# Relational graph layers: one stage closes a layer and makes the next layer's sources, its pieces dealt out between typed rows

## What was changed

`relational_turn(g, layer)` takes the place of the close of layer - 1 (for layers 1 and 2) and of the sources of the layer. The three calls become turn 0, edges 0, turn 1, edges 1, turn 2, edges 2 and a close that is now for the last layer alone. Within a turn every engine's program is unrolled. All that step n needs before its typed rows (close, gate, flip, z, self-loop, scores, and the clearing of its part of `acc`) is cut into seven slots; step 0 runs them all ahead, and the slots of step t + 1 run one at a time behind the typed rows of the seven bins of step t. `curT` and `zrow` have two buffers, part of them in the idle `edge_score`. The copy of the step's tiles into `cur`, or `rel`, is gone: TensorE flips straight from `x`, `h` or `acc`. The clearing of the whole of `acc` at the start (L252) becomes one clear of the z columns per step.

```diff
@@ attention_sources: the branch for the relational layers goes @@
-def attention_sources(g, name, inp, w_z, flip_w, w_src, w_dst, layer=None):
+def attention_sources(g, name, inp, w_z, flip_w, w_src, w_dst):
...
+def relational_turn(g, layer):
+
+    a, nc = g.a, g.nc
+    close, gated = layer > 0, layer == 1
+    with Pass(g, f"turn0{layer}") as p:
+        w_z, w_loop, b_rel = p.buffer("w_z", (P, D)), p.buffer("w_loop", (P, D)), p.buffer("b_rel", (P, D))
+        asrc, adst, w_rel = p.buffer("asrc", (P, D)), p.buffer("adst", (P, D)), p.buffer("w_rel", (P, RELS, D))
+        prod, er, half_row = p.buffer("prod"), p.buffer("er", (P, NB, HEADS)), RELS // 2 * (D + ZW)
+        room = g.edge_score[:, :, :].rearrange("p t h -> p (t h)")
+        curT = [room[:, s * NB * D:(s + 1) * NB * D].rearrange("p (b c) -> p b c", c=D) for s in range(2)]
+        zrow = [room[:, 2 * NB * D:2 * NB * D + NB * ZW].rearrange("p (b c) -> p b c", c=ZW), p.buffer("zrow", (P, NB, ZW))[:, :, :]]
+
+        idle = (g.x if layer else g.h)[:, :, :].rearrange("p b c -> p (b c)")
+        typed = [idle[:, n * half_row:(n + 1) * half_row] for n in range(3)]
+        typed.append(p.buffer("typed_rows3", (P, half_row))[:, :])
+        typed = [tile.rearrange("p (r c) -> p r c", c=D + ZW) for tile in typed]
+        if close:
+            w_fuse, b_gat, b_fuse = p.buffer("w_fuse", (P, 2, D)), p.buffer("b_gat", (P, D)), p.buffer("b_fuse", (P, D))
+            gat, hc, relT, gatT = p.buffer("gat"), p.buffer("hc"), p.buffer("relT"), p.buffer("gatT")
+            denom = p.buffer("denom", (P, NB, HEADS))
+        if gated:
+            w_gate, b_gate, w_tw = p.buffer("w_gate", (P, D)), p.buffer("b_gate", (P, D)), p.buffer("w_tw", (P, D))
+            gin = p.buffer("gin")
+        (loaded, flipped, kept, z_made, z_kept, loop_made, loop_kept, rows_ready, dst_kept, chain) = (
+            p.semaphore(n) for n in ("weights_in", "flipped", "kept", "z_made", "z_kept", "loop_made", "loop_kept",
+                                     "rows_ready", "dst_kept", "chain"))
+        rel_made, even_kept, odd_kept = p.semaphore("rel_made"), p.semaphore("even_kept"), p.semaphore("odd_kept")
+        even_read, odd_read = p.semaphore("even_read"), p.semaphore("odd_read")
+        even_out = [p.semaphore(f"even_out{s}") for s in range(2)]
+        odd_out = [p.semaphore(f"odd_out{s}") for s in range(2)]
+        if close:
+            gat_ready, fuse_made, hc_kept, h_ready = (p.semaphore("gat_ready"), p.semaphore("fuse_made"),
+                                                      p.semaphore("hc_kept"), p.semaphore("h_ready"))
+        if gated:
+            gate_product, gate_in, gate_made = (p.semaphore("gate_product"), p.semaphore("gate_in"),
+                                                p.semaphore("gate_made"))
+        uses = [NB - NB // 2, NB // 2]
+        FLIPS = 1 + 2 * close + gated
+        n_loads = 16 * (6 + 3 * close + 3 * gated)
+        nodes = g.h if close else g.x
+
+        def zheads(n):
+            return zrow[n % 2].rearrange("p b (h z) -> p b h z", h=HEADS)
+
+        def bin_at(n, j):
+            return n * NB + j
+
+        def slot_free(engine, out, t, j):
+            hold(engine, out[j % 2], (t * uses[j % 2] + j // 2) * 16)
+
+        with nc.Block() as block:
+            @block.sync
+            def _(sp):
...
+                tab = g.table0.rearrange("(b p r) c -> p b (r c)", p=P, r=RELS)
+                for t in range(NSTEPS):
+                    for j in range(NB):
+                        k = bin_at(t, j)
+                        sp.wait_ge(even_kept, k + 1)
+                        sp.dma_start(tab[:, k, 0:half_row], typed[j % 2].rearrange("p r c -> p (r c)")
+                                     ).then_inc(even_out[j % 2], 16)
+                        sp.wait_ge(odd_kept, k + 1)
+                        sp.dma_start(tab[:, k, half_row:2 * half_row], typed[2 + j % 2].rearrange("p r c -> p (r c)")
+                                     ).then_inc(odd_out[j % 2], 16)
+                for s in range(2):
+                    sp.wait_ge(even_out[s], 16 * NSTEPS * uses[s])
+                    sp.wait_ge(odd_out[s], 16 * NSTEPS * uses[s])
+
+            @block.tensor
+            def _(pe):
+                pe.wait_ge(loaded, n_loads)
+
+                def turn(tiles):
+                    for j in range(NB):
+                        ins = pe.transpose(g.bank[0][:, j * D:(j + 1) * D], tiles(j), g.ident[:, :])
+                    ins.then_inc(flipped, 1)
+
+                def ahead(n, slot):
+                    if slot == 0 and close:
+                        hold(pe, loop_kept, n)
+                        turn(lambda j: g.acc[:, bin_at(n, j), 0:D])
+                    if slot == 1 and close:
+                        pe.wait_ge(gat_ready, n + 1)
+                        pe.wait_ge(kept, FLIPS * n + 1)
+                        turn(lambda j: gat[:, j, :])
+                        pe.wait_ge(kept, FLIPS * n + 2)
+                        hold(pe, z_kept, n)
+                        product(pe, g, 1, [(relT, w_fuse[:, 0, :]), (gatT, w_fuse[:, 1, :])], fuse_made)
+                    if slot == 2 and gated:
+                        pe.wait_ge(hc_kept, n + 1)
+                        turn(lambda j: hc[:, j, :])
+                    if slot == 3 and gated:
+                        pe.wait_ge(kept, FLIPS * n + 3)
+                        product(pe, g, 1, [(relT, w_gate[:, :])], gate_product)
+                    if slot == 4:
+                        if close:
+                            pe.wait_ge(h_ready, n + 1)
+                            pe.wait_ge(kept, FLIPS * (n + 1) - 1)
+                        else:
+                            hold(pe, loop_kept, n)
+                        turn(lambda j: nodes[:, bin_at(n, j), :])
+                    if slot == 5:
+                        pe.wait_ge(kept, FLIPS * (n + 1))
+                        if close:
+                            pe.wait_ge(hc_kept, n + 1)
+                        else:
+                            hold(pe, z_kept, n)
+                        if gated:
+                            pe.wait_ge(gate_in, n + 1)
+                        product(pe, g, 1, [(curT[n % 2], w_z[:, :])], z_made)
+                        product(pe, g, 0, [(curT[n % 2], w_loop[:, :])], loop_made)
+
+                def typed_rows(t, j):
+                    for half in range(2):
+                        hold(pe, odd_read if half else even_read, bin_at(t, j))
+                        for q in range(2):
+                            r = half * 8 + q * 4
+                            ins = pe.matmul(g.bank[2 + half][:, q * 512:(q + 1) * 512], curT[t % 2][:, j, :],
+                                            w_rel[:, r:r + 4, :].rearrange("p r c -> p (r c)"), start=True, stop=True)
+                        ins.then_inc(rel_made, 1)
+
+                for slot in range(NB):
+                    ahead(0, slot)
+                for t in range(NSTEPS):
+                    for j in range(NB):
+                        typed_rows(t, j)
+                        if t + 1 < NSTEPS:
+                            ahead(t + 1, j)
+
+            @block.scalar
+            def _(act):
+                def keep(tile, count):
+                    act.wait_ge(flipped, count)
+                    act.activation(tile.rearrange("p b c -> p (b c)"), g.bank[0][:, 0:NB * D], ACT.Copy).then_inc(kept, 1)
+
+                def ahead(n, slot):
+                    if slot == 0 and close:
+                        hold(act, fuse_made, n)
+                        if gated:
+                            hold(act, gate_product, n)
+                        keep(relT[:, :, :], FLIPS * n + 1)
+                    if slot == 1 and close:
+                        keep(gatT[:, :, :], FLIPS * n + 2)
+                    if slot == 2 and gated:
+                        act.wait_ge(fuse_made, n + 1)
+                        keep(relT[:, :, :], FLIPS * n + 3)
+                    if slot == 3 and gated:
+                        act.wait_ge(gate_in, n + 1)
+                        act.activation(flat(gat), flat(gin), ACT.Sigmoid).then_inc(gate_made, 1)
+                    if slot == 4:
+                        hold(act, rel_made, (n - 1) * 2 * NB)
+                        keep(curT[n % 2], FLIPS * (n + 1))
+                    if slot == 5:
+                        act.wait_ge(z_made, n + 1)
+                        hold(act, dst_kept, n - 1)
+                        hold(act, odd_kept, (n - 1) * NB)
+                        act.activation(zheads(n)[:, :, :, 0:DH].rearrange("p b h z -> p (b h) z"),
+                                       g.bank[1][:, 0:NB * D].rearrange("p (k z) -> p k z", z=DH), ACT.Copy
+                                       ).then_inc(z_kept, 1)
+
+                def typed_rows(t, j):
+                    act.wait_ge(rel_made, 2 * bin_at(t, j) + 1)
+                    slot_free(act, even_out, t, j)
```

(135 more changed lines are left out.)

97 lines of the change are left out of this document (39 added, 58 removed).

## The program it belongs to

```python
def _L0_gnn_ref(feat, src, dst, etype, temporal_weight, ...):
    h = feat
    tw_mean = jnp.mean(temporal_weight)
    for l in range(3):
        ht = jnp.einsum('nd,rdo->nro', h, W_rel[l])          # 16 relations
        msg = ht[src, etype]
        h_rel = jax.ops.segment_sum(msg, dst, num_segments=n)
        h_rel = h_rel + h @ W_loop[l] + b_rel[l]
        z = (h @ W_gat[l]).reshape(n, H, DH)
        el = jnp.sum(z * attn_l[l], axis=-1)
        er = jnp.sum(z * attn_r[l], axis=-1)
        e = jax.nn.leaky_relu(el[src] + er[dst], 0.2)
        ...                                                   # softmax over a node's edges
        h_gat = jax.ops.segment_sum(alpha[:, :, None] * z[src], dst, num_segments=n)
        h_gat = h_gat.reshape(n, D) + b_gat[l]
        hc = jnp.concatenate([h_rel, h_gat], axis=1) @ W_fuse + b_fuse
        if l == 0:
            avg = jnp.full((n, 1), tw_mean, dtype=hc.dtype)
            gate = jax.nn.sigmoid(jnp.concatenate([hc, avg], axis=1) @ W_gate + b_gate)
            hc = hc * gate
        h = jax.nn.relu(hc)
    return h
```

## Baseline

| | before |
|---|---|
| median of 3 runs | 12654.36 us |
| the profiled execution | 12665.49 us |
| its span | 12663.7 us |
| PE, DVE, ACT, POOL busy | 67%, 72%, 27%, 53% |
| typed-row products (L358), 1176 records | 548.9 us busy, 467 ns each |

### One profiled run, no edit

The page is one execution under the profiler, slowest core; times in us unless marked ns, Lnnn a source line. Parts: engine busy times, 40 slices in busy tenths (PEclk is TensorE's granted clock), DMA queues, the critical chain, the costliest instruction groups (busy, mean ns, idle before and its releaser), DMA issues. The chain is left out here.

```text
span 12663.7 us, 169072 instructions
## 1 busy us (share of the span) xinstructions
PE 8474.6 (67%) x50988; PEld 6851.9 (54%) x50988; DVE 9118.0 (72%) x15379; ACT 3439.1 (27%) x7929; POOL 6770.1 (53%) x7047
## 2 busy tenths in 40 slices
PE   4555077886778877787737876267754888667884
PEld 3444035665356654566536665256543777667774
DVE  8666548995479974798757776578876777657776
ACT  0111033332333323333304554133331111101111
POOL 2777007773067750577507776067751666536663
PEclk8555588887888878888768887567766787778876
DMA  4333684443644446544507888022232777747775
GB/s 186 109 107 102 146 332 107 108 107 54 269 152 107 108 77 259 159 108 107 90 19 253 269 266 221 14 51 56 55 39 90 224 229 224 186 158 228 225 223 128
DMA packets 825742, 1884.50 MB, mean 149 GB/s; under 512 B 378601, under 2 KB 437430, under 8 KB 785512
## 3 DMA queue, kind: packets, MB, share of 16 engines
q0 software_dynamic: 306624, 795.04, 26.6%
q1 hardware_dynamic: 518312, 1079.56, 24.5%
HBM read 1284.84 MB, written 589.18 MB: 148 GB/s over the span
## 5 line engine op out<-in xcount | busy, mean ns | idle before, releaser
L972 POOL DMA_INDIRECT h<-table,edges_ring x3984 | 3767.8, 946 | 1548.9 <-issue 1160.5
L972 POOL DMA_INDIRECT edges_rows<-table,edges_ring x1512 | 1446.2, 957 | 548.2 <-issue 440.9
L1147 PE MATMUL bank<-h,edges_onehot 128*128 128x260 f32 (+1 forms) x5312 | 1601.9, 462 | 170.1 <-DVE h L1304 131.0
L1147 PEld LDWEIGHTS bank<-h,edges_onehot 128*128 128x128 f32 x5312 | 1195.9, 258 | 466.2 <-DVE h L1304 237.7
L2432 POOL DMA_INDIRECT rec<-dst,slots x782 | 840.3, 1075 | 433.8 <-issue 415.2
L1258 DVE TENSOR_TENSOR_SCAN bank<-edges_fresh,edges_top,bank 4x1024 f32<-4x1024 bf16 x440 | 1026.3, 2333 | 3.3 <-PE bank L1122 3.3
L1265 DVE TENSOR_TENSOR_SCAN edges_top<-edges_fresh,bank 4x1024 f32<-4x1024 bf16 x440 | 994.9, 2261 | 0.8 <-issue 0.5
L1122 PE MATMUL bank<-ident,edges_score 128*4 128x128 f32 x3520 | 642.9, 345 | 490.4 <-DVE edges_score L1298 488.7
L1486 PE MATMUL bank<-edges_w_e,edge_score 128*128 128x128 f32 x3520 | 878.0, 341 | 0.0
L961 POOL COPY edges_ring<-rel_idx 128x64 uint32<-128x64 uint32 (+1 forms) x42 | 10.3, 245 | 1616.6 <-POOLq L154 1616.5
L972 POOL DMA_INDIRECT acc<-table,edges_ring x664 | 689.9, 1039 | 253.1 <-issue 186.2
(11 more groups left out here) (416 smaller groups left out, 19777.0 us busy)
## 6 DMA issues: line engine op xcount, KB each, us to landing
table<-x SPq DMA_DIRECT2D x154, 1040.0 KB, 8.0
edge_score<-edge_feat SPq DMA_DIRECT2D x220, 512.0 KB, 4.2
edges_onehot<-onehot_d SPq DMA_DIRECT2D x220, 512.0 KB, 3.6
table<-h SPq DMA_DIRECT2D x77, 1040.0 KB, 7.9
table<-source_typed_rows SPq DMA_DIRECT2D x63, 1040.0 KB, 8.1
h<-table,edges_ring POOLq DMA_INDIRECT x3984
onehot_d<-edges_onehot SPq DMA_DIRECT2D x110, 512.0 KB, 3.6
flip_d<-edges_onehotT SPq DMA_DIRECT2D x110, 512.0 KB
```

The source lines that it names most:

```text
L972: pool.indirect_dma_start(out=rows[s % R][:, j, :], out_offset=None, in_=table, in_offset=bass.IndirectOffsetOnAxis(ap=ring[:, s * ST + j: ...
L1147: ins = pe.matmul(sum_b[k % 3], onehot[s][:, j, :], rows[s][:, j, A0:W], start=j == k * GT, stop=j == (k + 1) * GT - 1)
```

## On the chip

The edit saved 2.2% of the run time.

The kernel after takes 12367.15 us, the median of 4 runs (12353.67 to 12376.82), against 12653.62 us before: the ratio is 0.9776, with a 95% interval of 0.9763 to 0.9788, so 286 us less. The forecast was 12,330 us with a range of 12,255 to 12,430. The profiled execution of the kernel after took 12353.67 us, its span is 12351.9 us.

A forecast was written before the change was run, and what follows sets the result against it. Stores were taken as the floor of a merged stage, 252 us for 49 bins, with longer steps where a close is carried. Savings of 159, 133 and 47 us, together 339, less 15 for stalls, gave 12,330 us, range 12,255 to 12,430.

The forecast's parts named there:

- Stores as the floor: Merged source stages: a pair of stores per bin every 5.14 us, 49 bins 252 us, the floor after the first store.
- Turn 1, foretold as 340 us against 499: Merged stage with the gated close, from last edge sum to the edges: 340 us against 499, 159 saved.
- turn 2, foretold as 305 against 438: Merged stage with the plain close, by the same sum as the gated one: 305 us against 438, 133 saved.
- turn 0, foretold as 279 against 326: Merged stage without a close: 16 us to first store, 252 for 49 bins, 10.5 to edges; 47 saved.
- that of a step: Time per step of a turn: 42 us with a gated close, 37 with a plain close, 36 without.
- The other terms: Gated turn: 28.8 us to first h, 3 for weights, 13 to first store, last step 33, 10.5 to edges.
- TensorE's clock: Close's TensorE work, at granted clock 0.66 before, should run at the higher clock beside the typed rows.
- The busy times that the forecast added: TensorE in a merged stage: 108.6 us busy from the close on top of 251 us in the source stage.
- idle time between steps: Turn 0 loses only this and the 10.7 us clear; 12.3 us pass between steps' stores, 47 us saved in all.
- The 15 us held back: Reserve for stalls, kept back from the 339 us saved in the three turns together.
- the sum: Savings of the three turns, 159, 133 and 47 us: together 339 us.
- The way to the other side: Slots hold typed rows or unrolled programs starve: bin 7.5 us, 350 us more, about 12,670 us; chance of slower 0.02.

## Looking back

### Why the prediction was right, and where it was off

**The cause of the gain.** Below, a turn is the merged stage of a layer: turn 0 has no close ahead of its sources, turn 1 the gated close, turn 2 the plain one. A slot is one of the seven pieces of what a step needs before its typed rows. The kernel became 286 us faster (12367.15 us against 12653.62), for the most part because the close and the head of a step now run while the typed rows of another step leave by DMA. With the same merged stages but the seven slots in one lump behind a step's typed rows, the kernel took 12555.25 us, and the DMA share from turn 1's first store to its last was 0.59 instead of 0.78: dealing the slots out is worth 188 of the 286 us. The other 98 us are there without dealing out. In the profiles 85 us of them lie in the turns, 29 of these in turn 0, which merges nothing. Merging, dropped copies, shorter clears and unrolled programs were not told apart.

**Stores as the floor: right.** The forecast took 5.14 us for a bin's pair of stores and 252 us for 49 bins. With the buffer conflict taken away, turn 0 took 247.2 us from its first store to its last at a DMA share of 1.00 and 412 GB/s. The Trainium skill, in DMA: Bandwidth & Descriptors, section Where 436 GB/s comes from, holds that the HBM side binds transfers between SBUF and HBM at about 358 GB/s per core, which is a stack's 716 GB/s divided by two cores. The 412 GB/s measured here, with one core at work, is above that, and for one core alone the measurement decides.

**Turn 1, foretold as 340 us against 499, took 374 us, both from the last edge sum ahead; turn 2, foretold as 305 against 438, took 334; turn 0, foretold as 279 against 326, took 291.** Shares of the gain came out as 125, 104 and 35 us where 159, 133 and 47 were written. The term that was too small is that of a step: 42, 37 and 36 us were put in, and 47.8, 43.3 and 38.5 us measured. The other terms came out 1 us shorter in turn 1 and 9 us shorter in turn 2: the first store of turn 1 came 47.6 us behind the last edge sum (45 foretold), of turn 2 34.5 (40 foretold), and the last step of both was 29 us instead of 33. In turn 0 the first store came 20.2 us behind the first weight load, with 16 foretold, and the 49 bins took 260.4 us instead of 252.

**Why a step was longer.** The forecast named the stops of TensorE as the reason but not the places. Two were found. First, at the end of each step, in turns 0 and 2 above all, the next step's first typed rows waited: they use the same buffer as the last bin's, since a step has seven bins and the buffer goes by the place in the step. In the step read from turn 2, ScalarE waited 8.04 us for that store. With the buffer chosen by the bin's number instead, steps took 35.7, 44.4 and 38.6 us, and the kernel 12307.29 us. The conflict is as old as the source stage before the change; there 15 us passed from the last bin's first store to the next step's, for the head of the step, where 10 pass now, and the forecast did not look below that head. Second, in turn 1 TensorE waited 3.60 us for h in each step. Behind that wait its granted clock was 0.74, and the seven flips and eight products that followed took 6.1 us instead of 4.6. With VectorE's gated product moved one slot ahead, the wait was 0.71 us, the clock behind it 1.00, the step 43.4 us, and the kernel 12347.85 us. If the two gains (4.4 and 3.4 us) add up, which no run shows, a step of turn 1 would take 40 us by this estimate, below the 42 put in.

**A third place stays open.** Behind the second bin of a step 9 to 13 us pass between two stores in turns 1 and 2, also with either edit, against 3.4 to 6.5 in turn 0. There TensorE flips the attention half and makes the fused product.

**What did not make a step long.** With half of the typed products left out, a step of turn 2 still took 43.8 us; one of turn 1 fell to 44.3 us, and the kernel took 12371.05 us in its one run. With VectorE's scores spread over two slots, the kernel stayed at 12372.74 us.

**TensorE's clock: right.** The forecast was that the close's work would run at the higher clock beside the typed rows. The granted clock was 0.66 in the close before and 0.91 in the source stage, and it is 0.94 in turn 1 and 0.93 in turn 2, where 1.00 is the level of 2.4 GHz and 0.50 that of 1.2 GHz: mostly the low level between the short products and long waits of the close, almost always the high one beside the typed products. The busy times that the forecast added, 109 and 251 us, are of windows that reach into the edge stages. Alone, the gated close was 95.4 us busy and layer 1's source stage, from first store to last, 221.1 us. Six sevenths of the one and all of the other are 303 us, an estimate from these two; turn 1, from first store to last, held the same work in 257.6 us. With half the typed products gone the granted clock fell to 0.75 in turn 2. The Trainium skill, in TensorE: Matmul & The Clock Gate, section What's actually happening, says that the default is throttled and activity releases it; by that rule, fewer products cost clock, and the trace agrees.

**Turn 0: right in kind, wrong in the reason.** The forecast credited its gain to idle time between steps, filled by the slots. With the slots in a lump turn 0 was 297.1 us against 291.0: dealing out brings only 6 us of its 35. 7 us lie ahead of the first store, which came 27.0 us behind the first weight load and now comes 20.2 us behind it, since the clear of `acc`, 10.7 us in one piece before, takes 0.83 us per step. The second buffers for curT and zrow are not it either: with one each, turn 0 took 295.2 us. For the other 20 us or so there remain the dropped copy ahead of the flip, for which TensorE had waited 4.5 us a step in the mean, and the unrolled programs. The copy is the likelier by the trace; neither was tried alone.

**The 15 us held back, and the sum.** The turns gave 263 us where the sum had 339, so the reserve of 15 us was too small by 61. The time came closer, 37 us from the forecast, because stages with unchanged code were shorter as well: the profiles put 48 us there, the medians leave 23. The part behind turn 2, the same code in every kernel, took 7530 us before and 7489 after, but 7531 in another of the changed kernels. So this part looks like chance, and it was luck that it brought the time closer to the forecast.

**The way to the other side** that the forecast named was a bin of 7.5 us, from held queues or unrolled programs that starve. The mean bin took 6.8 us in turn 1 and 6.2 in turn 2, and 5.5 in turn 0; the one that comes near 7.5 carries a gated close that the kernel before paid for by itself. Starving was not seen: with nothing to wait for that the profile shows, TensorE's weight loads for the typed products stood idle for 68.6 us in turn 1, and for 62.4 us in the source stage of the same layer before.

### What to carry to other kernels

A serial chain next to a stage that waits for stores is best cut into pieces that go between the items of that stage: here this gave 188 us of the 286. When the head of a step is hidden, look at what lay under it: buffers that alternate by the place in a step clash at each border if a step has an odd number of items; choosing the buffer by the running number of the item gave 60 us. Put a piece that another engine's queue waits for ahead of that engine's bulk work; moving one such product ahead of one bin was worth 19 us. A wait costs more than its length when the clock falls with it: one 2.9 us shorter made a step 4.4 us shorter.

### What the runs showed that I had not expected

Taking half of its largest products from TensorE made nothing faster in turn 2: its busy time fell from 240.32 to 202.03 us while the granted clock fell from 0.93 to 0.75. Turn 1's step did become 3.5 us shorter. And second buffers for two tiles, which a lumped order seemed to need, were worth nothing there (12555.25 us with them, 12554.71 without).
